# The two grouped mixtures work on gathered rows of the chosen tokens

**Profile.** The page is one execution under the profiler, slowest core; times in us unless marked ns, Lnnn a source line. Parts: engine busy times, 40 slices in busy tenths (PEclk is TensorE's granted clock), DMA queues, the critical chain, the costliest instruction groups (busy, mean ns, idle before and its releaser), DMA issues.

```text
span 1316.3 us, 17653 instructions
## 1 busy us (share of the span) xinstructions
PE 1137.6 (86%) x5473; PEld 882.0 (67%) x5473; DVE 1036.5 (79%) x2444; ACT 651.4 (49%) x1221; POOL 110.7 (8%) x125
## 2 busy tenths in 40 slices
PE   5999997699999799999457899996895357899997
PEld 4788886366666688888437688885445337688886
DVE  6788887588886688888886788888749876788887
ACT  3677773066656477777003566662101102566663
POOL 1000002333322100000201000001000201000000
PEclk9999998699999799999777899999997787799999
DMA  4312120332311122211000222220000000221201
GB/s 129 117 64 76 65 96 1 104 102 84 97 50 49 39 92 69 74 52 61 1 0 0 98 80 64 80 64 1 0 0 0 1 0 1 98 80 64 80 33 32
DMA packets 42679, 72.39 MB, mean 55 GB/s; under 512 B 4116, under 2 KB 26040, under 8 KB 38520
## 3 DMA queue, kind: packets, MB, share of 16 engines
q1 hardware_dynamic: 42488, 71.35, 16.7%
q0 software_dynamic: 128, 0.26, 0.1%
HBM read 63.99 MB, written 9.70 MB: 56 GB/s over the span
## 4 chain that ended last, share of the span: by engine, by line
PE 79%; DVE 14%; ACT 3%; issue 2%; SPq 1%; DMA 1%; POOL 0%; ACTq 0%; DVEq 0%
PE psum_all L581 9%; PE psum_all L583 9%; PE psum_all L582 9%; PE psum_all L568 9%; PE psum_all L570 9%; PE psum_all L569 9%; PE psum_all L670 3%; PE psum_all L778 3%; PE psum_all L690 3%; PE psum_all L658 3%; DVE small L1008 2%; PE psum_all L552 2%; PE psum_all L541 2%; PE psum_all L756 2%; PE psum_all L788 2%
## 5 line engine op out<-in xcount | busy, mean ns | idle before, releaser
L1117 DVE TENSOR_TENSOR bigr<-big,bigr 128x512 fp32r<-128x512 f32 x384 | 241.9, 685 | 0.0
L893 ACT ACTIVATE big<-psum_all,b1T 128x512 f32<-128x512 f32 x256 | 179.6, 702 | 84.8 <-PE psum_all L570 84.7
L895 ACT ACTIVATE big<-psum_all 128x512 f32<-128x512 f32 x256 | 159.1, 621 | 119.4 <-PE psum_all L570 119.2
L581 PE MATMUL psum_all<-bigr,w2h 128*128 128x512 f32 x512 | 202.7, 396 | 8.4 <-DVE bigr L1120 8.4
L568 PE MATMUL psum_all<-xTh,w1h 128*128 128x512 f32 x512 | 207.2, 405 | 0.0
L570 PE MATMUL psum_all<-xTh,w1l 128*128 128x512 f32 x512 | 205.9, 402 | 0.0
L569 PE MATMUL psum_all<-xTl,w1h 128*128 128x512 f32 x512 | 205.9, 402 | 0.0
L583 PE MATMUL psum_all<-bigr,w2l 128*128 128x512 f32 x512 | 200.3, 391 | 0.0
L582 PE MATMUL psum_all<-bigr,w2h 128*128 128x512 f32 x512 | 200.2, 391 | 0.0
L1115 DVE CAST bigr<-big 128x512 fp32r<-128x512 f32 x128 | 54.7, 428 | 114.0 <-ACT big L893 58.0
L893 ACT ACTIVATE bigr<-psum_all,b1T 128x512 fp32r<-128x512 f32 x192 | 133.8, 697 | 0.0
(11 more groups left out here) (212 smaller groups left out, 1585.5 us busy)
## 6 DMA issues: line engine op xcount, KB each, us to landing
big<-gates SPq DMA_DIRECT2D x32, 1024.0 KB, 4.7
w<-in_L_ffn_W_dram SPq DMA_DIRECT2D x32, 256.0 KB, 3.2
w<-in_L_ffn_moe_w_dram SPq DMA_DIRECT2D x32, 256.0 KB, 3.1
bigr<-qaug SPq DMA_DIRECT2D x16, 256.0 KB, 2.9
qaug<-xTh SPq DMA_DIRECT2D x6, 256.0 KB, 3.1
kaug<-xTh SPq DMA_DIRECT2D x6, 256.0 KB, 3.0
bigr<-kaug SPq DMA_DIRECT2D x24, 64.0 KB, 2.4
qaug<-xTl SPq DMA_DIRECT2D x6, 256.0 KB, 3.1
```

What stands on the lines that cost most here:

```text
L581: mm(y, w2h[:, u, h], hh[:, v, h], start=(h == 0), stop=False)
L893: act_of = lambda dst: A(dst, psum[h][:], ACT.Relu, bias=bias)
L895: act_of = lambda dst: A(dst, psum[h][:], ACT.Gelu)
L1117: tt(hl[:, v, h], hid[:, v, h], hh[:, v, h].bitcast(F32), ALU.subtract).then_inc(s_hpart, 1)
```

**Old kernel.**

| what | before |
|---|---|
| time, median of three runs | 1318.8 us |
| the profiled execution: its own time, its span | 1318.03 us, 1316.3 us |
| TensorE busy in the span | 1137.6 us (86%) |
| VectorE, ScalarE, GpSimd busy | 1036.5, 651.4, 110.7 us |
| granted TensorE clock, mean | 0.922 |
| chain that ended last: TensorE, VectorE, ScalarE | 79%, 14%, 3% |

**Reference program.**

```python
x = _ln(hidden_after_attn, ln2_weight, ln2_bias).reshape(-1, H)      # 2048 x 128
probs = softmax(x @ router_weight)                                   # 8 experts
top_p, top_i = top_k(probs, 2); top_p = top_p / sum(top_p)
cap = ceil(N * 2 / 8 * 1.25)                                         # 640 slots for each expert
keep = within < cap                                                  # tokens over the cap are dropped
exp_in = padded_tokens.reshape(8, cap, H)
act = gelu(einsum('ech,ehf->ecf', exp_in, moe_w1))                   # 128 -> 512
exp_out = einsum('ecf,efh->ech', act, moe_w2)                        # 512 -> 128
moe = zeros((N, H)).at[padded_ids].add(exp_out * padded_probs)
return hidden_after_attn + moe
```

**Change tried.** The mixtures of A and C stay as they were. In D and F the normalised rows and the gates are written to a table in DRAM (`rows`, 128 + 8 numbers for each token) and x plus half of the attention's output to a second one (`sums`). Matmuls with constant matrices and a few VectorE operations work out, for each of an expert's 640 slots, the token that fills it. GpSimd then issues for each expert 5 indirect transfers that gather 128 rows each into SBUF, and 5 that add 128 rows of results to `sums` in DRAM; the additions of an expert wait until those of the expert before have all landed. TensorE turns the gathered rows (5 transposes), does the first layer as before with high and low parts, but for 640 columns in two halves (384 and 256), and the second layer with plain f32 operands: 5 x 4 matmuls of 128 columns for each expert, and no split of the hidden values. After the last addition D loads x back from `sums`, and F copies `sums` to the output.

```diff
+        big_at[0] = 0
+        xg = [carve(SB * ROW).rearrange("p (i w) -> p i w", i=SB) for _ in range(3)]
+        xs_raw = carve(CAP)
+        ehid = carve(HB * CAP).rearrange("p (h t) -> p h t", h=HB)
+        ey = [carve(CAP).rearrange("p (i c) -> p i c", i=SB) for _ in range(2)]
+        of_tile = carve(CAP)
+        counts = carve(P + 1)
...
+        rows_d = nc.dram_tensor("rows", (B * T, ROW), F32, kind="Internal").ap()
+        sums_d = nc.dram_tensor("sums", (B * T + CAP, C), F32, kind="Internal").ap()
...
+                of_tiles = lambda v: v.rearrange("(k p) c -> p k c", p=P)
+                for c in range(B):
+                    sp.wait_ge(s_src, 4 * (first_src[s] + 1) + c + 1)
+                    sp.dma_start(of_tiles(rows_d[T * c:T * c + T, 0:C]), xn[:, TB * c:TB * c + TB]).then_inc(s_rows, 16)
+                sp.wait_ge(s_gate, 2 * moe_no[s] + 2)
+                sp.dma_start(of_tiles(rows_d[:, C:ROW]), gate[:]).then_inc(s_rows, 16)
+                for c in range(B):
+                    sp.wait_ge(s_half, 4 * m + c + 1)
+                    sp.dma_start(of_tiles(sums_d[T * c:T * c + T]), x[:, TB * c:TB * c + TB]).then_inc(s_m0, 16)
+                weights1(2)
+                for e in range(2, E):
+                    if e + 1 < E:
+                        weights1(e + 1)
+                    weights2(e)
+                if s == stages[-1]:
+                    return
+                sp.wait_ge(s_sum, 16 * SB * E * (m + 1))
+                for c in range(B):
+                    sp.dma_start(x[:, TB * c:TB * c + TB], of_tiles(sums_d[T * c:T * c + T])).then_inc(s_back[c], 16)
+
...
+                if stages[-1] in "DF":
+                    src = sums_d[T * c:T * c + T].rearrange("(p t) c -> p (t c)", t=4)
+                    sp.dma_start(out[c].rearrange("(p t) c -> p (t c)", t=4), src).then_inc(s_out, 16)
+                    continue
...
+            def chosen_experts(s):
+
+                m = gqa_no[s]
+
+                def gather(e):
+                    k, u = E * m + e, (E * m + e) % 3
+                    pool.wait_ge(s_idx, k + 1)
+                    if k >= 3:
+                        pool.wait_ge(s_ye, 2 * (k - 2))
+                    for h, (b0, nb) in enumerate(HALVES):
+                        for i in range(b0, b0 + nb):
+                            pool.indirect_dma_start(xg[u][:, i], None, rows_d,
+                                                    bass.IndirectOffsetOnAxis(take_at[:, e, i:i + 1], 0)).then_inc(s_xg[u][h], 16)
+
+                def scatter(e):
+                    k, u = E * m + e, e % 2
+                    if e == 0:
+                        pool.wait_ge(s_m0, 16 * B * (m + 1))
+                    elif k:
+                        pool.wait_ge(s_sum, 16 * SB * k)
+                    for h, (b0, nb) in enumerate(HALVES):
+                        pool.wait_ge(s_ye, 2 * k + h + 1)
+                        for i in range(b0, b0 + nb):
+                            pool.indirect_dma_start(sums_d, bass.IndirectOffsetOnAxis(put_at[:, e, i:i + 1], 0),
+                                                    ey[u][:, i], None, compute_op=ALU.add).then_inc(s_sum, 16)
+
+                pool.wait_ge(s_rows, 16 * (B + 1) * (m + 1))
+                for e in range(3):
+                    gather(e)
+                for e in range(E):
+                    scatter(e)
+                    if e + 3 < E:
+                        gather(e + 3)
+
...
+            def chosen_experts(m, no):
+
+                def place(e, h):
+
+                    k, (b0, nb) = E * m + e, HALVES[h]
+                    pe.wait_ge(s_u if e == 0 else s_rx, m + 1)
+                    if e or h:
+                        pe.wait_ge(s_ird, 2 * k + h)
+                    for i in range(nb):
+                        ins = mm(psum[7][:, (P + 1) * i:(P + 1) * i + P + 1], of_tile[:, P * (b0 + i):P * (b0 + i) + P], of_expert[:, e],
+                                 start=True, stop=True)
+                    ins.then_inc(s_ips, 1)
+
+                def turn_rows(e):
+
+                    k, u = E * m + e, (E * m + e) % 3
+                    for h, (b0, nb) in enumerate(HALVES):
+                        pe.wait_ge(s_xg[u][h], 16 * nb * (k // 3 + 1))
+                        if k:
+                            pe.wait_ge(s_gx, 2 * k - 1 + h)
+                        for i in range(nb):
+                            ins = nc.tensor.transpose(psum[3 + h][:, P * i:P * i + P], xg[u][:, b0 + i, 0:C], ident)
+                        ins.then_inc(s_gt, 1)
+
+                def first(e, h):
+
+                    k, u, (b0, nb) = E * m + e, e % 2, HALVES[h]
+                    pe.wait_ge(s_wlow, k + 1)
+                    pe.wait_ge(s_gl, 2 * k + h + 1)
+                    at = slice(P * b0, P * (b0 + nb))
+                    for j in range(HB):
+                        n = 2 * HB * k + HB * h + j
+                        if n >= 3:
+                            pe.wait_ge(s_hid, n - 2)
+                        o, fs = psum[n % 3][:, 0:P * nb], slice(P * j, P * j + P)
+                        mm(o, w1h[:, u, fs], xs_high[:, at], start=True, stop=False)
+                        mm(o, w1h[:, u, fs], xs_low[:, at], start=False, stop=False)
+                        mm(o, w1l[:, u, fs], xs_high[:, at], start=False, stop=True).then_inc(s_fps, 1)
+
+                def second(e, h):
+
+                    k, u, (b0, nb) = E * m + e, e % 2, HALVES[h]
+                    pe.wait_ge(s_sw2[u], 16 * (k // 2 + 1))
+                    pe.wait_ge(s_hid, 2 * HB * k + HB * h + HB)
+                    if k:
+                        pe.wait_ge(s_ye, 2 * k - 1 + h)
+                    for i in range(nb):
+                        for j in range(HB):
+                            ins = mm(psum[5 + h][:, P * i:P * i + P], ehid[:, j, P * (b0 + i):P * (b0 + i) + P], w2[:, u, j],
+                                     start=(j == 0), stop=(j == HB - 1))
+                    ins.then_inc(s_yps, 1)
+
+                pe.wait_ge(s_slot_in, 16)
+                pe.wait_ge(s_gate, 2 * no + 1)
+                mm(psum[7][:, 0:P], rt[:, 6].rearrange("p t e -> p (t e)"), sc["upto"], start=True, stop=True).then_inc(s_cum, 1)
+                pe.wait_ge(s_tiles, m + 1)
+                mm(psum[7][:, P:P + 1], sc["tiles_before"], icol[:, 0, 0:1], start=True, stop=True).then_inc(s_base, 1)
+                for e in range(3):
+                    for h in range(2):
+                        place(e, h)
+                turn_rows(0)
+                for e in range(E):
+                    first(e, 0)
+                    first(e, 1)
+                    if e + 3 < E:
+                        place(e + 3, 0)
+                    second(e, 0)
+                    if e + 1 < E:
+                        turn_rows(e + 1)
+                    if e + 3 < E:
+                        place(e + 3, 1)
+                    second(e, 1)
...
+                def rows(e):
+                    k = E * m + e
+                    for h, (b0, nb) in enumerate(HALVES):
+                        act.wait_ge(s_gt, 2 * k + h + 1)
+                        at = slice(P * b0, P * (b0 + nb))
+                        affine = dict(scale=lnw[:, 2:3], bias=lnw[:, 3:4])
+                        A(xs_high[:, at], psum[3 + h][:, 0:P * nb], ACT.Identity, **affine)
+                        A(xs_raw[:, at], psum[3 + h][:, 0:P * nb], ACT.Identity, **affine).then_inc(s_gx, 1)
+
+                rows(0)
+                for e in range(E):
+                    for h, (b0, nb) in enumerate(HALVES):
+                        for j in range(HB):
+                            n = 2 * HB * (E * m + e) + HB * h + j
+                            act.wait_ge(s_fps, n + 1)
+                            A(ehid[:, j, P * b0:P * (b0 + nb)], psum[n % 3][:, 0:P * nb], ACT.Gelu).then_inc(s_hid, 1)
+                    if e + 1 < E:
+                        rows(e + 1)
...
-                    dve.wait_ge(s_rank, rank_no[r] + 1)
...
-                    seq(tt(gate[:], gate[:], rt[:, 9], ALU.mult))
-                dve.drain().then_inc(s_gate, 1 if kind == 1 else 2)
-                experts(kind, r, last_stage)
...
+                def split_first(e):
+                    k, u = E * m + e, e % 2
+                    dve.wait_ge(s_sw1[u], 16 * (k // 2 + 1))
+                    if k >= 2:
+                        dve.wait_ge(s_fps, 2 * HB * (k - 1))
+                    V.tensor_copy(w1h[:, u], w1[:, u]).then_inc(s_wcast, 1)
+                    dve.wait_ge(s_wcast, k + 1)
...
+                def place(e, h):
+                    k, (b0, nb) = E * m + e, HALVES[h]
+                    counted, tok, spare = (icol[:, 1 + i, 0:SB] for i in range(3))
+                    dve.wait_ge(s_ips, 2 * k + h + 1)
+                    blocks = psum[7][:, 0:(P + 1) * nb].rearrange("p (i w) -> p i w", w=P + 1)
+                    seq(V.tensor_copy(tok[:, b0:b0 + nb], blocks[:, :, P]))
```

(218 more changed lines are left out.)

47 lines of the change are left out of this document (24 added, 23 removed).

**Effect.** Faster: a run takes 5.7% less time than it did.

The kernel takes 1244.61 us (median of four runs, 1242.06 to 1245.47) against 1317.84 us for the kernel before in the same comparison: a ratio of 0.9429, with a 95% interval of 0.9388 to 0.9471. The forecast was 1200 us with a range of 1110 to 1300.

What follows compares the result with a forecast made beforehand. GpSimd's indirect transfers were to replace TensorE as the limit: 96 us plus waits of 8, 15 and 10 us, about 130 us per mixture instead of 189, so 118 us less for two: 1200 us, range 1110 to 1300.

Steps and rivals of the forecast that it cites:

- That TensorE bounded the mixtures before, and would stop doing so: Grouped mixtures: TensorE busy 183.4 of 190.5 and 181.2 of 187.5 us before; afterwards it no longer sets the end.
- 58 to 87 us of work: TensorE's predicted need for one mixture after the change, instead of 181 us.
- The slower branch: Second layer's 160 matmuls of 128 f32 columns at half the pace: about 40 us instead of 21 us.
- 0.13 us: Second layer: spacing of 128-column f32 matmuls, from eight that took 1.06 us; 160 of them make 21 us.
- That GpSimd's transfers become the limit: Each mixture: 80 indirect transfers issued one after the other on GpSimd become the new limit, about 96 us.
- 1.2 us for a transfer, 96 us for a mixture: GpSimd's assumed hold per indirect transfer, 80 per mixture; a plain transfer's 0.58 us gave 46 us, twice that 93.
- 8 us for tables and first slots: Wait after the experts are chosen, for the tables and first slots: some 8 us beyond the 1126 us mark.
- 15 for the first expert's way: Wait from the first expert's gather to its result, and for its additions: some 15 us.
- 10 for the last additions and the reload: Wait at a mixture's end for the last additions and the reload of x: some 10 us.
- the 189 us of before: Time taken for one grouped mixture before the change, against about 130 us after.
- the 130 us of after: Predicted time of one mixture with the change: GpSimd's transfers and the waits around them, 59 us less than before.
- Waits for landed additions: Slower case: additions land so late each expert waits for the one before; slower by over 1% had 0.12 in all.

**Why the direction was right and the time 45 us too low.**

**The main cause.** The two mixtures no longer end by TensorE but by GpSimd, which issues 80 indirect transfers for each of them, one behind the other and with hardly a pause. With plain transfers of the same bytes in their place the kernel took 1154.4 us instead of 1244.6; with two thirds of the first layer's matmuls left out it stayed at 1244.3. So the time with the change is set by how long GpSimd is held by each indirect transfer, and some 90 us of the 164 us that the smaller computation gave with plain transfers (1318 to 1154) went back into that.

**That TensorE bounded the mixtures before, and would stop doing so: right; its work was put a little low.** It was busy for 181 of 187.5 us in the last mixture before. Now it is busy for about 98 of 152 us in D's, and in the 88 us in the middle it waited 19 us for gathered rows. The forecast gave it 58 to 87 us of work. The 98 us lie above that, at a granted clock that went from 0.50 (1.2 GHz) in the 17 us of routing and tables, where it was busy for 4 us, to 0.86 in the middle; before, the mean was 0.97. With plain transfers TensorE had 89 us of work in D's mixture. In the middle it was then busy for all of 47.5 us at a clock of 1.00 (2.4 GHz), and an expert took 9.8 us: with GpSimd's cost gone it is the limit again. The slower branch was the true one for the second layer: twelve of its 128-column f32 matmuls took 2.84 us, 0.24 us each.

```profile
804.41 2.84 PE L792 MATMUL psum_all<-w,big 128*128 128x128 f32 x24
```

The trace counts each such matmul as two instructions (the 320 of the two second layers stand as 640 in the profile after), and so does the row of the kernel before from which 0.13 us had been read.

**That GpSimd's transfers become the limit: right. Their size: the step that failed.** The forecast took 1.2 us for a transfer, 96 us for a mixture. A gather comes 1.25 us after the one before, an addition 1.87 us: 40 x 1.25 + 40 x 1.87 = 125 us, 29 us more for each mixture. The gathers were sized well; the additions were not told apart from them. Written without adding, the same 128 rows held GpSimd for 0.97 us instead of 1.55, and the kernel took 1201.0 us. That this is the forecast's own figure is luck: per mixture the queue was then still 5 us over the 96 (40 x 1.25 + 40 x 1.27 = 101) and the forgotten routing added 6.6, against some 4 us by which the waits were overrated and some 9 by which the stretch of before was taken too short (both below). The cost is only in small part that of the rows: with 64 rows instead of 128 an addition still took 1.40 us. Nor is it a crowded chip: the last additions of a mixture took 1.55 us too, when VectorE was busy for 1.0 of 21.9 us and the transfer engines for 0.35 of the time instead of 0.59. What in the adding takes the 0.58 us stays open.

**What 1.55 us is.** An addition's record is the time for which it holds GpSimd, not that in which the data moves. The chain that ended last shows the landing 3.17 us after the start of the last addition of D, while in the middle of a mixture GpSimd starts the next transfer after 1.87 us:

```profile
868.59 3.17 DMA sums<-big,put_at
```

The Trainium skill (Perfetto Trace Analysis, DMA Instruction — SWDGE (GPSIMD)) says that the profiler ends such an instruction when the last descriptor, the order for one piece of the transfer, has been generated. The trace agrees in that the record ends well before the landing, 1.55 against 3.17 us.

**The waits around the transfers: about right in all, wrong in their parts.** The forecast had 8 us for tables and first slots, 15 for the first expert's way and 10 for the last additions and the reload, 33 us. The last mixture, F's, takes from 1079.4 us to the end at 1240.3 us, 160.9 us: 6.6 us of routing, 10.7 of tables and slots, 135.0 from the first gather to the end of the last addition, and 8.6 of landing and copying out. Of the 135 us, about 125 are transfers, 5.4 the wait before the first addition (5.7 in D), and two waits of 1.9 and 2.1 us stand before the last two experts, where no gathers lie between one expert's additions and the next:

```profile
1096.72 1.32 POOL L612 DMA_INDIRECT big<-rows,take_at  x1 [27.12 <-issue]
...
1121.34 1.62 POOL L624 DMA_INDIRECT sums<-big,put_at  x1 [5.42 <-DVE big L1359]
...
1211.85 1.56 POOL L624 DMA_INDIRECT sums<-big,put_at  x1 [2.10 <-DMA sums<-big,put_at]
...
1222.73 1.55 POOL L624 DMA_INDIRECT sums<-big,put_at  x1 [1.88 <-DMA sums<-big,put_at]
...
1230.17 1.55 POOL L624 DMA_INDIRECT sums<-big,put_at  x1 [0.30 <-issue]
```

So the forecast's three waits were 10.7, about 5.5 and 12.6 us. The routing was forgotten: it stood in the 189 us of before and was not added to the 130 us of after. Waits for landed additions were feared as the way to a slower kernel; 4 us in each mixture is what they cost, since in the other experts five gathers, 6.3 us of them, lie between and hide the landing of some 3.2 us. The Trainium skill (DMA: Bandwidth & Descriptors, Two DMAs through the same engine are not ordered) gives a reason for waiting: only the completion semaphore orders a read-modify-write behind the one before. No run here left the order out.

**The sum.** By the same stretch, from the end of the router's logits to the end of the kernel, F's mixture took 196.8 us before (1119.5 to 1316.3) and 160.9 after. D's, to the start of the next norm, took 199.3 and 162.1 us. That is 35.9 and 37.2 us less, together the 73 us measured (1317.8 - 1244.6). The two profiled executions are 76.0 us apart; the rest lies in the other stages, which the change leaves alone. The forecast had 59 us for each mixture. The missing 22 are the 29 us of the transfers and the 6.6 us of routing, less 4 us by which the waits were overrated (29 instead of 33 us) and less some 9 us by which these stretches were longer before than the 189 us taken for them.

**What to carry to other kernels.**

Before dense work is replaced by gathered rows, count the indirect transfers and price each by what it holds the issuing engine for, with additions priced apart from gathers: here 1.25 and 1.87 us for 128 rows, so one mixture needs at least 125 us as long as GpSimd issues 80 of them, whatever the matmuls take. An addition of 64 rows cost nearly as much as one of 128, so cutting work by making transfers smaller gains little. What could pay, and was not tried here, is fewer of them, or adding up on VectorE, which was busy for 30 of the 88 us in the middle of a mixture. A run with plain transfers in the place of indirect ones, wrong rows and all, tells what the limit behind them is: here TensorE, and 91 us for a mixture from the first gather to the end of the last transfer instead of 135.

**What the runs showed of the hardware that was not expected.**

Adding in flight costs GpSimd 0.58 us for each transfer of 128 rows (1.55 against 0.97 us), and it changes how the transfer is cut. The pages of the profile list the DMA queues (queue: packets, MB, share of 16 engines). GpSimd's queue has, in this order, for the change, with additions of 64 rows, and with results written and not added:

```profile
q0 software_dynamic: 14144, 10.95, 9.1%
```

```profile
q0 software_dynamic: 9024, 8.33, 6.9%
```

```profile
q0 software_dynamic: 5184, 10.95, 5.7%
```

The bytes of the first and the last are the same, but adding makes 14144 - 5184 = 8960 packets more. The queue carries 162 transfers, these 160 and two plain ones, and without adding that is 32 packets for each. With adding, each of the 80 additions has 112 packets more, 144; with 64 rows it has 80, that is 64 fewer. So an addition has one packet for each row that is added, and 16 more. They explain at most a part of the 0.58 us: 64 rows and packets fewer took 0.15 us off, and by that 112 make an estimated 0.26 us.
